# Macaron block on one core: weight preparation in four groups between the first job's chunks, down product 11 chunks behind, Hadamard fold by two accumulating products

## The edit

The up and gate weights are prepared in four groups of two chunks each (256 channels of both matrices). Group 0 is made first, and the other three between the first job's chunks, as are the down weights (chunks 5 to 9). The input of the first job is loaded ahead of the weights, in two halves, and is normalised, split and transposed ahead of the weight work. The down product runs 11 chunks behind, on a ring of 14 activations, and the first 11 chunks use two pairs of PSUM banks instead of three. VectorE's add and subtract are gone: TensorE multiplies the first half by the Hadamard matrix and adds the second half by the same matrix or its negative in the same bank, so each bank takes two float32 products where it took one. The maximum over all partitions goes by a transpose and a product with ones on TensorE. The last job's down product goes one 128-row tile at a time over all eight chunks, each into a bank of its own, and each tile is stored by itself. The mixing stage of a group comes one job later for most groups. Cut to its core:

```diff
@@ -55,16 +55,25 @@
     KB = D // P
     NC = INTER // P
     NG = 4
-    PIECES = [(0, 0, 2), (0, 2, 4), (1, 0, 4), (2, 0, 4), (3, 0, 4)]
-    WD_TOP = (INTER // 4) ** 0.5
-    LAG = 3
+    WD_TOP = INTER ** 0.5
+    LAG = 11
+    RING = LAG + 3
     NB = 3
     HT = TT // 2
...
-    MIX_JOB = [2, 3, 4, 6, 7, 9, 10, 12]
+    MIX_JOB = [3, 4, 5, 7, 8, 10, 11, 13]
     MIX_OF = {j: g for g, j in enumerate(MIX_JOB)}
...
-        act = sb("act", [P, NC, 2, SLOT], F16)
+        act = sb("act", [P, RING, 2, SLOT], F16)
...
-        TP = [T, Dn]
-        HP = [G, U]
-        TWD = [Dn[0], Dn[1], G[0], G[1]]
-        HWD = [T[0], T[1], Dn[0], Dn[1]]
...
+        LAST = [GB[0], UB[0], GB[1], UB[1]]
+        TWD = [T[1], T[0], T[1], T[0]]
+        HWD = [Dn[0], Dn[1], Dn[0], Dn[1]]
...
+            for h in range(2):
+                sp.dma_start(xs[:, 0, HT * h:HT * h + HT, :], x_d[0][:, HT * h:HT * h + HT, :]).then_inc(x0_in[h], 16)
             load_w(0)
-            load_w(1)
             sp.dma_start(rows[0:2 * NC, :], ws_ug.rearrange("(r c) -> r c", c=P)).then_inc(rows_in, 16)
             sp.dma_start(rows[C_SUG, :], su_ug.rearrange("(r c) -> r c", c=P)).then_inc(rows_in, 16)
-            load_w(2)
             sp.dma_start(rows[C_SUD, :], su_dp.rearrange("(r c) -> r c", c=P)).then_inc(rows_in, 16)
             sp.dma_start(rows[C_WSD, :], ws_dp.rearrange("(r c) -> r c", c=P)).then_inc(rows_in, 16)
+            sp.dma_start(su_bc[:, :], su_ug.rearrange("(a d) -> a d", a=1).to_broadcast([P, D])).then_inc(su_in, 16)
+            load_w(1)
+            load_w(2)
+            load_w(3)
+            load_wd(0)
...
+            def transpose_first():
+                for h2 in range(2):
+                    for h in (HI, LO):
+                        sp.wait_ge(xhl_ready, 2 * h2 + h + 1)
+                        sp.dma_start_transpose(
+                            xT[:, 0, h, HT * h2:HT * h2 + HT].rearrange("p t k s -> p (t k) s"),
+                            xhl[:, h, HT * h2:HT * h2 + HT].rearrange("p t d -> p (t d)")).then_inc(xT0_in, 16)
+
+            transpose_first()
...
 
+            pool.memset(ones[:, :], 1.0).then_inc(consts, 1)
+
             pool.wait_ge(consts, 3)
+            pool.wait_ge(ln_small[PREP], 1)
+            pool.tensor_tensor(rstd[:, PREP], ve[:, PREP], mhalf[:, :], ALU.pow).then_inc(ln_small[PREP], 1)
+
+
+            for b in range(2):
+                pool.wait_ge(wd_scaled, b + 1)
+                wd_butterfly(pool, 0, b, wd_bfl)
+            ln_scalars(PREP, 1)
+            for b in range(2):
+                pool.wait_ge(wd_bfl, 2 * b + 2)
+                pool.wait_ge(wd_sq, b + 1)
+                wd_butterfly(pool, 1, b, wd_bfl)
...
             def w_transposes(q):
-                hf, kind = divmod(q, 2)
-                pe.wait_ge(w_scaled, 4 * q + 4)
-                if q >= 2:
-                    pe.wait_ge(bfl_ready, 2 * (q - 1))
-                for kb in range(KB):
-                    for i in range(4):
-                        last = pe.transpose(TP[q % 2][kb][:, i * P:(i + 1) * P],
-                                            wn[:, kind, 4 * hf + i, kb * P:(kb + 1) * P], ident[:, :])
+                if q >= 1:
+                    pe.wait_ge(bfl_ready, 2 * q)
+                for kind in (UP, GATE):
+                    for i in range(2):
+                        pe.wait_ge(w_scaled, 4 * q + 2 * kind + i + 1)
+                        for kb in range(KB):
+                            last = pe.transpose(T[kb][:, (2 * kind + i) * P:(2 * kind + i + 1) * P],
+                                                wb[:, q % 2, kind, i, kb * P:(kb + 1) * P], ident[:, :])
                 last.then_inc(w_T, 1)
 
             def w_folds(q):
-                pe.wait_ge(bfl_ready, 2 * (q + 1))
                 if q == 0:
-                    pe.wait_ge(had_ready, 1)
-                    pe.wait_ge(cols_ready, 1)
-                if q >= 2:
-                    pe.wait_ge(wlo_ready, 2 * (q - 1))
-                for kb in range(KB):
-                    last = pe.matmul(HP[q % 2][kb][:, :], had[:, :], bfl[:, q % 2, kb, :], start=True, stop=True)
-                last.then_inc(w_fold, 1)
-
-            w_transposes(0)
-            w_transposes(1)
-            w_folds(0)
-            w_transposes(2)
-            w_folds(1)
-            w_transposes(3)
-            w_folds(2)
-            w_folds(3)
+                    pe.wait_ge(had_ready, 2)
+                if q == NG - 1:
+                    pe.wait_ge(m2d_ready, 1)
+                pe.wait_ge(bfl_ready, 2 * q + 2)
+                for kb, sign in ((0, had), (1, nhad)):
+                    if q >= 1:
+                        pe.wait_ge(wlo_ready, 2 * (q - 1) + kb + 1)
+                    pe.matmul(Dn[kb][:, :], had[:, :], bfl[:, q % 2, 0, :], start=True, stop=False)
+                    pe.matmul(Dn[kb][:, :], sign[:, :], bfl[:, q % 2, 1, :], start=False, stop=True).then_inc(w_fold, 1)
+
+            def mx_transpose():
+                pe.wait_ge(mx_ready, 2)
+                pe.wait_ge(wlo_ready, 2 * (NG - 1))
+                pe.transpose(Dn[0][0:2, 0:P], mx[:, :], ident[:, :]).then_inc(mx_T, 1)
+
+            def mx_broadcast():
+                pe.wait_ge(m2d_ready, 1)
+                pe.wait_ge(consts, 4)
+                pe.wait_ge(bfl_ready, 2 * NG)
+                pe.matmul(T[0][:, 0:2], ones[:, :], m2d[:, :], start=True, stop=True).then_inc(mx_bcast, 1)
 
...
             def wd_folds(r):
 
                 pe.wait_ge(wdT_ready, r + 1)
+                if r < 2:
+                    pe.wait_ge(wlo_ready, 2 * NG)
+                else:
+                    pe.wait_ge(wdlo_ready, 2 * (r - 1))
                 pe.matmul(HWD[r][:, :], had[:, :], wdT[:, r % 2, :], start=True, stop=True).then_inc(wd_fold, 1)
...
+            def prepare(K):
+
+                if K % 2 == 0 and K // 2 + 1 < NG:
+                    w_folds(K // 2 + 1)
+                if K in (1, 3):
+                    w_transposes((K + 3) // 2)
+                if K == 3:
+                    mx_transpose()
+                if K == 5:
+                    mx_broadcast()
+                if 5 <= K < 9:
+                    wd_transposes(K - 5)
+                if 6 <= K < 10:
+                    wd_folds(K - 6)
...
                 for t in range(TT):
                     for n, (a, w) in enumerate(((HI, HI), (HI, LO), (LO, HI_DN))):
-                        mm = pe.matmul(Dn[t // 2][:, (t % 2) * D:(t % 2 + 1) * D], act[:, c, a, t * P:(t + 1) * P],
-                                       wdn[:, c, w, :], start=(c == 0 and t % 2 == 0 and n == 0),
-                                       stop=(c == NC - 1 and n == 2), skip_group_check=True)
+                        mm = pe.matmul(Dn[t // 2][:, (t % 2) * D:(t % 2 + 1) * D],
+                                       act[:, K % RING, a, t * P:(t + 1) * P], wdn[:, c, w, :],
+                                       start=(c == 0 and t % 2 == 0 and n == 0), stop=(c == NC - 1 and n == 2),
+                                       skip_group_check=True)
...
+            def down_last(t):
+
+                K0 = NJ * NC - NC
+                if t == 0:
+                    pe.wait_ge(a32_ready, NJ * NC)
+                for c in range(NC):
+                    if t == 0:
+                        pe.wait_ge(alo_ready, K0 + c + 1)
+                    for n, (a, w) in enumerate(((HI, HI), (HI, LO), (LO, HI_DN))):
+                        mm = pe.matmul(LAST[t][:, 0:D], act[:, (K0 + c) % RING, a, t * P:(t + 1) * P], wdn[:, c, w, :],
+                                       start=(c == 0 and n == 0), stop=(c == NC - 1 and n == 2))
+                mm.then_inc(down_done, 1)
+
+            w_transposes(0)
+            w_folds(0)
+            w_transposes(1)
+            pe.wait_ge(cols_ready, 1)
             for K in range(NJ * NC):
                 j, c = divmod(K, NC)
-                if c == 0:
-                    pe.wait_ge(xT_in, j * 32 + 32)
-                if K == 2:
-                    pe.wait_ge(wdlo_ready, 4)
+                if K == 0:
+                    pe.wait_ge(xT0_in, 4 * 16)
+                elif c == 0:
+                    pe.wait_ge(xT_in, j * 32)
+                if j == 0 and c % 2 == 0:
+                    pe.wait_ge(wlo_ready, c + 2)
+                if K == LAG:
+                    pe.wait_ge(wdT_ready, 4)
                 up_gate(K, c, j % 2)
+                prepare(K)
                 if K == LAG:
                     pe.wait_ge(wdlo_ready, NC + 1)
                 if K >= LAG:
                     down(K - LAG)
-            for K in range(NJ * NC - LAG, NJ * NC):
+            for K in range(NJ * NC - LAG, NJ * NC - NC):
                 down(K)
+            for t in range(TT):
...
 
...
+            def scale_rows(q):
+
+                sc.wait_ge(rinv_ready, q + 1)
+                if q >= 2:
+                    sc.wait_ge(w_T, q - 1)
+                for kind in (UP, GATE):
```

(215 more changed lines are left out.)

197 lines of the change are left out of this document (78 added, 119 removed).

## What the kernel has to compute

```python
def fwht(x):                       # normalised Walsh-Hadamard transform of the last dim
    n = x.shape[-1]; h = 1
    while h < n:
        x = x.reshape(-1, n // (2 * h), 2, h)
        a, b = x[:, :, 0, :], x[:, :, 1, :]
        x = stack([a + b, a - b], axis=2).reshape(-1, n)
        h *= 2
    return x / sqrt(n)

def ffn(x):                        # W_up, W_gate: 1024 x 256; W_down: 256 x 1024
    x = fwht(x * SU_ug) / 64
    up   = x @ W_up.T   * (Wscale_ug[:1024] * 64)
    gate = x @ W_gate.T * (Wscale_ug[1024:] * 64)
    x = fwht(silu(gate) * up * SU_dp) / 64
    return x @ W_down.T * (Wscale_dp * 64)

x = x + 0.5 * ffn(layernorm(x))
x = x + layernorm(x) @ (Wr + Wc) + bias   # two triangular decay matrices, run as scans along the row
x = x + 0.5 * ffn(layernorm(x))
```

## The kernel as it stood

| what | value |
|---|---|
| time, median of 3 runs | 547.4 us (547.4 to 549.48) |
| profiled execution, own time / span | 547.88 / 545.8 us |
| TensorE busy | 524.2 us (96% of the span) |
| VectorE / ScalarE / GpSimd busy | 370.3 / 234.5 / 123.7 us |
| share of TensorE in the chain that ended last | 91% |
| TensorE's first product of the first chunk | 36.26 us after the span's start |
| TensorE's idle time behind chunk 2 | 4.26 us, ended by VectorE's split of the down weights |
| ScalarE per chunk: silu, high part of the activation | 680 and 630 ns |
| VectorE per chunk: product with up, low part | 745 and 790 ns |
| ScalarE per 128 x 256 tile of a normalisation | 585 ns |

### Profiler output for the unedited kernel

One profiled execution on the slowest core, in us unless ns is written; L12 is line 12 of the kernel. 1 busy time (PEld: TensorE's weight loads), 2 busy tenths in 40 slices (PEclk: granted clock), 3 DMA queues, 4 the chain that ended last, 5 costly groups with the idle time before them and its releaser, 6 DMA issues.

```text
span 545.8 us, 7940 instructions
## 1 busy us (share of the span) xinstructions
PE 524.2 (96%) x3145; PEld 313.0 (57%) x3145; DVE 370.3 (68%) x664; ACT 234.5 (43%) x400; POOL 123.7 (23%) x147
## 2 busy tenths in 40 slices
PE   3786999999999999999999999999999999999997
PEld 2343565656565656565656565656565656565655
DVE  6957545479798786469787547979745795454343
ACT  5745434362534434352443436253433534343331
POOL 3907010151433310052431015143101411010000
PEclk9897999999999999999999999999999999999999
DMA  7820202011020202001020102112030202012011
GB/s 240 337 40 1 40 0 40 1 20 20 1 38 2 40 1 40 1 19 20 0 40 2 38 1 59 19 40 40 0 78 1 66 14 59 19 40 40 0 40 38
DMA packets 40331, 20.95 MB, mean 38 GB/s; under 512 B 34508, under 2 KB 36840, under 8 KB 40296
## 3 DMA queue, kind: packets, MB, share of 16 engines
q1 hardware_dynamic: 40296, 20.47, 14.3%
HBM read 7.88 MB, written 4.19 MB: 22 GB/s over the span
## 4 chain that ended last, share of the span: by engine, by line
PE 91%; DVE 4%; issue 2%; DMA 1%; SPq 1%; POOL 0%; ACT 0%; DVEq 0%; POOLq 0%; ACTq 0%
PE Dn L452 31%; PE T L440 20%; PE U L440 20%; PE G L440 20%; DMA wn<-in_L_ffn_W_up_dram 1%; DVE wug L617 1%; DVE bfl L609 1%; DVE rmax L598 0%; DVE xhl L635 0%; DVE wdn L709 0%; DVE stats L622 0%; SPq L245 0%; DVE xs L734 0%; DVE rmax L600 0%; DVE xhl L631 0%
## 5 line engine op out<-in xcount | busy, mean ns | idle before, releaser
L452 PE MATMUL Dn<-wdn,act 128*128 128x256 f16 x1536 | 188.1, 273 | 0.0
L452 PEld LDWEIGHTS Dn<-wdn,act 128*128 128x128 f16 x1536 | 150.3, 98 | 44.1
L569 ACT ACTIVATE act<-a 128x512 f16<-128x512 f32 x128 | 80.6, 630 | 200.5 <-DVE a L721 200.5
L721 DVE SCALAR_TENSOR_TENSOR a<-U,beta,sil 128x512 f32<-128x512 f32 x86 | 64.1, 745 | 111.1 <-PE U L440 83.4
L440 PE MATMUL G<-xT,wug 128*128 128x512 f16 x516 | 125.4, 379 | 0.0
L440 PE MATMUL U<-xT,wug 128*128 128x512 f16 x516 | 125.4, 379 | 0.0
L440 PE MATMUL T<-xT,wug 128*128 128x512 f16 x504 | 117.9, 384 | 4.3 <-DVE wdn L709 4.3
L727 DVE SCALAR_TENSOR_TENSOR act<-act,a 128x512 f16<-128x512 f16 x128 | 101.1, 790 | 0.1
L440 PEld LDWEIGHTS U<-xT,wug 128*128 128x128 f16 x516 | 50.5, 98 | 60.9
L566 ACT ACTIVATE sil<-G,sug 128x512 f32<-128x512 f32 x86 | 58.5, 680 | 56.1 <-PE G L440 56.1
L440 PEld LDWEIGHTS T<-xT,wug 128*128 128x128 f16 x504 | 49.8, 99 | 56.8 <-DVE wdn L709 4.7
(11 more groups left out here) (97 smaller groups left out, 228.0 us busy)
## 6 DMA issues: line engine op xcount, KB each, us to landing
xs<-in_L_attn_x_dram SPq DMA_DIRECT2D x8, 512.0 KB, 12.2
out_dram<-xs SPq DMA_DIRECT2D x16, 256.0 KB, 2.0
wn<-in_L_ffn_W_gate_dram SPq DMA_DIRECT2D x2, 512.0 KB, 6.5
wds<-in_L_ffn_W_down_dram SPq DMA_DIRECT2D x2, 512.0 KB, 6.2
wn<-in_L_ffn_W_up_dram SPq DMA_DIRECT2D x2, 256.0 KB, 2.9
wn<-in_L_ffn_W_up_dram SPq DMA_DIRECT2D x1, 512.0 KB, 8.0
xT<-xhl SPq DMA_TRANSPOSE x32, 3.0
mix_bc<-in_L_attn_weight_dram SPq DMA_DIRECT2D x1, 256.0 KB, 7.3
```

Of the source, the lines that this page charges most:

```text
L452: mm = pe.matmul(Dn[t // 2][:, (t % 2) * D:(t % 2 + 1) * D], act[:, c, a, t * P:(t + 1) * P], wdn[:, c, w, :], start=(c == 0 and t % 2 == ...
L569: sc.activation(act[:, c, HI, :], a32[:, K % NB, :], ACT.Copy, scale=1.0 / LO_UP)\
L721: dve.scalar_tensor_tensor(a32[:, K % NB, :], UB[K % NB][:, :], beta[:, c:c + 1], sil[:, K % NB, :], ALU.mult, ALU.mult).then_inc(a32_read ...
```

## Forecast, written ahead of the run

The prediction took TensorE to bound the kernel from the first chunk on. With 22 us removed, 18 us of work moved onto its path and 4 us of waits, the sum was 0: 547.0 us, range 541.5 to 552.5.

## Timing with the edit

Change in run time: -0.35%.

| | before | after |
|---|---|---|
| time, median | 548.09 us (14 runs) | 546.08 us (14 runs) |
| ratio to before, 95% interval | | 0.9965, 0.9958 to 0.9973 |
| span of the profiled execution | 545.8 us | 544.0 us |
| TensorE busy | 524.2 us | 527.7 us |
| TensorE's first product of chunk 0 | 36.26 us | 20.61 us |

What follows compares the result with a forecast made beforehand.

Steps and rivals of the forecast that it cites:

- the three chances: Whole kernel's time: 0.34 faster by over 0.5%, 0.38 within 0.5%, 0.28 slower.
- the 14 us of the sum: Opening: TensorE's first chunk starts at about 22 us instead of 36.26, counted as 14 us less.
- the waits: Chunks 0 to 9, two bank pairs and ScalarE in order: TensorE waits in several places, 4 us with a little lost clock.
- The start of the first chunk: Opening, with one weight group ahead and VectorE and ScalarE as its chain: a start at about 22 us.
- The wait for the down weights and the slow products behind it: Early chunks on TensorE: the 4.26 us wait goes, and the 2.3 us lost by the twelve products behind it.
- The work added between the chunks: TensorE between chunks: folds 10.5 us, two groups of transposes 2, down weights 5.5; 18 us moved onto the path.
- The tail: Kernel's end: eviction shrinks from four tiles to one, with a smaller store, about 1.2 us less.
- The doubled folds eat the gain: TensorE between chunks: doubled folds, four float32 products per group, and interleaving eat what the early start gives.
- the sum itself: Whole kernel: 22 us removed, 18 us of TensorE work and 4 us of waits added, sum 0.

## Afterwards

### Why the prediction was right, and which of its steps was wrong

**What caused the measured outcome.** The change moved the start of the first chunk from 36.26 to 20.61 us and took away 6.5 us of waiting and slow products around chunk 2, together 22 us, and the tail gave 0.7 us. Against this stand 19.1 us of weight work that TensorE now does between the first chunks, and 2.1 us of waits there. 15.65 + 6.5 + 0.7 - 19.1 - 2.1 is 1.7 us, against the 1.8 us by which the span fell. An early start is worth only the time in which TensorE had stood idle ahead of it, and that fell by just 1.9 us, from 13.9 to 12.0; the other 13.8 us of the earlier start are work that went behind it. TensorE's idle time fell by 5.3 us in all, and its work grew by 3.5 us. With the three weight groups put ahead of the first chunk again, and the down weights' inputs ready early, the kernel took 552.0 us, 5.9 us more, and TensorE began at 37.32 us: the 16.7 us of earlier start come down to at most 5.9 us of gain.

**The time: right, but a weak test.** 547.0 us was forecast and 546.08 measured, no change beyond 0.5% being the likeliest case. The range was 11 us wide for an effect of 2 us and the three chances were nearly equal, and the sizes of the terms missed in both directions: the earlier start gave 1.65 us more than the 14 us of the sum and the waits were 1.9 us shorter, against 1.1 us more work and 0.5 us less from the tail. That these cancel in part is luck.

**The start of the first chunk: right in kind, 1.4 us off.** The prediction put it at about 22 us; it is 20.61 us.

**The wait for the down weights and the slow products behind it: right.** Both are gone, 6.5 us. The prediction put this down to the new order, and did not name what in the kernel before made the wait so long: GpSimd's reduction over the partitions, whose result was used 7.5 us after its start. With that step alone moved to TensorE in the kernel before (1.7 us), the time was 545.1 us, a ratio of 0.9944 (0.9925 to 0.9963), about as much as the whole change with its 0.9965 (0.9958 to 0.9973) or a little more. But in that run the first chunk also started 3.2 us later, which alone took most of the wait away, and chunk 2 began only 1.2 us earlier than before. So the step is shown to be part of the wait's cause, not all of it: the split of the down weights by ScalarE and VectorE comes next.

**The work added between the chunks: right in size.** 18 us were forecast and 19.1 measured, of which about 1 us is waiting inside the records of the transposes. The prediction called all of it moved; 5.1 us of it are new, the second products of groups 1 to 3. The waits were put at 4 us and came to 2.1, or 3.1 with that 1 us.

**The tail: 1.2 us forecast, 0.7 measured.** VectorE's last work shrank from 1.66 to 0.48 us as forecast. But the four tiles of the kernel before began 0.6 us before the end of TensorE's last product (541.71 against 542.32), so they overlapped with it, and the last one now begins just behind it (541.25 against 541.21). From VectorE's end to the end of the span it is 2.3 us against 2.4.

**"The doubled folds eat the gain": wrong.** The prediction took TensorE for the limit from the first chunk on and charged the second product of each bank to the path because TensorE is busy there. Leaving out the six second products of groups 1 to 3, 5.1 us of TensorE work, gave 545.85 us against 546.08: nothing clear of the noise. The work came back as waits of 1.5, 1.7 (2.57 instead of 0.85) and 1.5 us and some slow products. With VectorE's add and subtract put back instead, the kernel took 545.6 us, the same within the intervals. The step that failed is the sum itself: it added TensorE's work and its waits as if they were independent, while in the first five chunks a second chain is as long as TensorE's own. That chain goes through ScalarE and VectorE in program order (silu, product with up, high part, high part of the weights, scalings, silu again), and in the chain of waits of the kernel after it holds every piece from 18.87 to 45.42 us. This is shown by a run in which only ScalarE's order changed: with the scalings of groups 2 and 3 moved into the 4.56 us in which ScalarE waits for the scales, the kernel took 543.6 us, 2.4 us less, though each engine did the same work. Halving the folds on top of that gave 542.7 us, again hardly less, since VectorE's split of the weights then ends two of the waits (1.25 and 1.95 us).

**What stays open.** How much of the 5.9 us belongs to the interleaving of the groups alone: a wait of 2.96 us for the down weights and 1.69 us of slow products behind it remained in that run, so 1.3 us is an estimate and not a measurement. In the run with the maximum moved alone, the opening came 1.65 us later in its profile, which its edit does not explain. No run has the new order with GpSimd's reduction kept, so it is not shown whether the kernel after needed the faster reduction: its down weights are first needed at chunk 11, at 70.34 us, and not at chunk 2. The longer lag of the down product, the later mixing stage and the new tail were not tried alone either.

### What to carry to other kernels

Moving preparation between the first tiles gains only the idle time of the engine that does the tiles; price it as that idle time (here 1.9 us), not as the earlier start (15.65 us). Where an engine hardly waits, its work may still be free, as another chain can be just as long: look at which engines the chain of waits names in that stretch before charging or saving work on the busy one. Before rearranging a stage, look for one slow step behind its longest wait (here 7.5 us from start to use, hidden in a record of 0.37 us); the kernel with that step alone replaced was 3.2 us faster, where the whole rearrangement gave 2.0.

### What the runs showed of the hardware

**A reduction over the partitions on GpSimd.** Its record lasts 0.37 us, its result was used 7.5 us after its start; a transpose, a reduction along the row and a product with ones took 1.7 us from the first product to the same use. Counted from the maximum per partition being ready, it is 8.1 against 4.9 us, since the transpose had to wait for its turn on TensorE. The Trainium skill (GPSIMD Engine Reference, Engine selection) gives a reduction along the partitions to GpSimd. For two values per partition this case's rows say otherwise, and they decide here.

**TensorE after a pause.** In the kernel before, twelve products behind a wait of 4.26 us took 5.03 us where they otherwise take 2.75 us; the granted clock of the stretch from 45 to 50 us was 0.50, which is the lower level, 1.2 GHz. With the folds halved, behind a wait of 2.57 us the eight transposes took 1.94 us and the six products of the next gate 2.16 us, against 1.54 and 1.46 us at the same place in the kernel after, behind a wait of 0.85 us, and the granted clock from 40 to 45 us was 0.66, a mix of both levels. So part of what the shorter folds saved went into the clock.

**Small VectorE operations beside GpSimd.** In the run with the three groups and the down weights' scalings ahead of the first chunk, three tiny operations of VectorE on 128 x 16 and 128 x 8 values took 0.97 to 1.19 us while GpSimd worked on the down weights, and 0.12 to 0.20 us as soon as it had ended. VectorE, then GpSimd, in the timeline of that run:

```profile
37.18 0.97 DVE L771 TENSOR_TENSOR sug<-rmax,cols 128x16 f32<-128x16 f32 x1
38.19 1.19 DVE L772 TENSOR_SCALAR sug<-sug,sumx 128x16 f32<-128x16 f32 x1
39.41 1.18 DVE L773 SCALAR_TENSOR_TENSOR asg<-sug 128x8 f32<-128x8 f32 x1
40.62 0.17 DVE L775 TENSOR_SCALAR asg<-asg 128x8 f32<-128x8 f32 x1
```

```profile
33.19 7.38 POOL L249 TENSOR_TENSOR wds<-wds 128x512 f32<-128x512 f32 x6 [5.44 <-ACT xn L581]
```

GpSimd's six operations end at 40.57 us, and the next small one behind that takes 0.17 us. In the kernel after the same thing sits on the chain of waits: VectorE's 2 x 2 operation ahead of the last folds took 0.92 us while GpSimd was at work, against 0.22 us in the run above, where GpSimd was idle. The Trainium skill (SBUF — State Buffer, SBUF: two separate sides) says that some VectorE operations, among them those with two inputs in SBUF, share a port pair with GpSimd which one instruction holds to its end, so that "the other fully blocks". These rows agree: each of the three small operations takes about as long as one of GpSimd's, 7.38 / 6 = 1.23 us. Not every operation pays: in the kernel after, VectorE's low part of an activation at 31.68 us took 0.70 us beside GpSimd, where it takes 0.68 alone.
